# Second attention of a two-layer adaLN kernel: its output is turned by eight products with 128 adjacent stationary columns instead of sixteen with 64 strided ones

## The chip, the cores and the metric

One Trainium2 chip, eight cores. Every core runs the same program on a batch element of its own, and the cores exchange nothing. The time is the device time of the slowest core in microseconds (us).

## The reference, cut to what matters

Two layers, each of adaLN modulation, attention, and a feed-forward part (a mixture of experts in the first layer, FP4-quantized linears in the second). The change touches the attention of the second layer. With S = 512 positions, D = 128, H = 8 heads, and value vectors of the whole width D per head:

```
q = (xn @ Wq + bq).reshape(B, S, H, dk).transpose(0, 2, 1, 3)          # dk = 16
k = (xn @ Wk + bk).reshape(B, S, H, dk).transpose(0, 2, 1, 3)
v = (xn @ Wv + bv).reshape(B, S, H, D).transpose(0, 2, 1, 3)
p = jax.nn.softmax(scores, axis=-1)
att = jnp.einsum('bhst,bhtd->bhsd', p, v)
out = att.reshape(S, B, D, H).sum(axis=-1).reshape(B, S, D)
```

The last line doesn't bring the heads back beside their positions: it reinterprets memory. A row of the output belongs to one head and eight consecutive queries, and 16 numbers (a sum over groups of eight values) of each of the eight queries stand side by side in it. So the kernel folds `Wv` to 16 columns per head beforehand, and then has to lay the result of query 8s+r of a head at row s, columns 16r to 16r+15, of that head's 64 rows. The result is multiplied by a gate `ga` and added to `x`.

## The kernel before, in words

One core holds 512 positions as four blocks of 128 partitions. TensorE (PE) works through a list of tasks, `c_tasks`, in the second layer; ScalarE (ACT), VectorE (DVE) and GpSimd (POOL) walk the same list and do their share of each task, each in order. Semaphores tie them together. The tasks that matter here:

- `S` scores, whose row maxima DVE takes (L653); `MP` and `M`: the maxima are turned and added to the queries. `M` of the last pair of heads comes right after the first `OT` and is preceded by dummy products on a tile of zeros (L233, "keep"), which are there for PE's clock; `MP` on DVE stands behind DVE's part of that `OT`.
- `T`: scores again with keys on the partitions (L499), and their exponential by ACT (L595) into `c_pt`.
- `PV`: the weighted sum of values. Two groups g = 0, 1 of four heads; for each of four key blocks four products (L517), one per head, each with 32 stationary columns (16 values, a one whose product is the softmax sum, the rest zeros) and 512 queries moving. Head h lands on partitions 32h to 32h+31 of one PSUM bank, `pv`.
- After the last `PV` of a group ACT copies the bank to SBUF, `ot` (L606, 128x512). That is ACT's part of `("PV", g, 3)`.
- `OT`: two blocks a of 64 output partitions, and for each block eight residues r: the stationary side is `ot[:, r:S:8]`, 64 columns that lie 32 bytes apart, the moving side is 34 columns of `c_heads` (two heads t of the pair, 16 gates and a one each), which pick heads 2a and 2a+1 out of the four and multiply by the gate. Sixteen products (L533), each in fp32 and shown in the trace as two passes with a weight load each. DVE takes the reciprocal of the sums (L685) and multiplies (L687).
- `XT`, `GU`, `GV`, `TR`, `DN`: turning, gate product, up product, turning and down product of the FP4 part; `F1` and `FQ` are DVE's chains of normalization and quantization. `("XT", 0)` stands between the last `PV` and `("OT", 1)`; behind `("OT", 1)` come `GU 0`, `GV 0`, `GU 1`, `GV 1`, and then 24 dummy products ahead of `("XT", 1)`. On DVE the chain `F1` of the second half starts with group 1's output.

The order on ACT around the end of the second group is: last exponential, preload of the Silu table (L1537), copy to `ot`, copy of `f_xT` (L1083). On DVE it is: last steps of the first `F1` chain (L355 to L360), then its part of `("OT", 1)`.

The table `c_heads` is made by POOL in the mixture stage (L1443, L1447); the same memory serves as scratch (`sign`) for the gates' signs much earlier.

Of the kernel before, what the change touches and what calls it, by code (L numbers as in the profile page):

```python
# [10 lines left out]
ALU = mybir.AluOpType  # L11
# [22 lines left out]
class Attention:  # L34
# [8 lines left out]
    def __init__(self, name, heads, causal):  # L43
# [9 lines left out]
        self.scale = 1.0 / math.sqrt(self.dk)  # L53

        self.keep = {"HT": (22 if causal else 38) * BANK, "M": (3 if causal else 4) * BANK, "KB": (5 if causal else 2) * BANK, "K": 2 * BANK, "Q": BANK,
                     "S": [0] * self.tiles if causal else [2 * BANK, 0, 0, 0]}
# [7 lines left out]

        self.place = {k: (u, starts[u] + c) for u, unit in enumerate(self.units) for k, c in unit}

    def keys(self, q):
# [296 lines left out]
class AttentionPhase:  # L364
# [35 lines left out]
    def head_keys(self, h):  # L400

        return self.shared["head_keys"][:, h % HEAD_KEYS, :]

    KINDS = ("HT", "QB", "KB", "Q", "K", "V", "S", "M", "OT", "P1", "P2")

    def tensor(self, pe, kind, *k):
# [4 lines left out]
        if kind in self.KINDS:  # L411
# [29 lines left out]
            if kind == "OT":  # L441
                pe.wait_ge(sem["ot_ready"], sum(k) + 1)
            if kind == "P1":
# [58 lines left out]
        if kind == "PV":  # L502
            g, kb = k
            if kb == 0:
                self.slot("V", 0).wait_read(pe)
                wait_all(pe, w["vaug_ready"])

                wait(pe, sem["ot_ready"], g)
            u, c = att.place[kb]
            if att.causal:  # L510
                by_head = self.by_head(4 * g, u)
                pe.wait_ge(sem["masked"], TB * g + (TB // 2 + 4 if by_head else kb + 1))
            else:
                pe.wait_ge(sem["p_ready"], self.transposed(4 * g + 3, u) + 1)
            first = att.first_query(kb)
            for h in range(4):
                last = nc.tensor.matmul(pv[SPARE * h:SPARE * (h + 1), first:S], self.vaug[:, kb, 4 * g + h, :],  # L517
                                        pt[:, g % 2, h, c:c + S - first], start=kb == 0, stop=kb == TB - 1)
            if kb == TB - 1:
                last.then_inc(sem["pv_ready"], 1)  # L520
        if kind == "OT":
# [4 lines left out]
            else:  # L526

                if k[0] == 0:
                    wait_all(pe, w["heads_ready"])
                for a in range(2):  # L530
                    out = bank[64 * a:64 * (a + 1), 0:16 * (dk + 1)].rearrange("p (t r c) -> p r t c", t=2, r=8)
                    for r in range(8):
                        last = nc.tensor.matmul(out[:, r], ot[:, r:S:8], w["heads"][:, r, a, :, :],  # L533
                                                start=True, stop=True)
        if kind == "P1":
# [9 lines left out]
    def scalar(self, act, kind, *k):  # L545
# [52 lines left out]
        if kind == "PV" and k[1] == TB - 1:  # L598
            g = k[0]
            act.wait_ge(sem["pv_ready"], g + 1)  # L600
            if g:

                self.slot("OT", g - 1).wait_ready(act)
            for half in att.halves(g):
                part = slice(att.blocks(*half)[0] * P, (att.blocks(*half)[-1] + 1) * P)
                nc.scalar.activation(sh["ot"][:, part], sh["pv"][:, part], ACT.Copy).then_inc(sem["ot_ready"], 1)  # L606
        if kind == "P1":
# [5 lines left out]
    def vector(self, dve, kind, *k):  # L613
        nc, att, sh, w, sem = self.nc, self.att, self.shared, self.w, self.sem
        qs = sh["qs"]
        dk = att.dk
# [50 lines left out]
        if kind == "M":  # L667
            s = k[0]
            nc.vector.tensor_tensor(qs[:, s, :], qs[:, s, :].bitcast(F32), bank, ALU.add).then_inc(slot.read, 1)
        if kind == "OT":  # L670
            g = k[0]
# [511 lines left out]
def adaln_two_layers(nc, i, out):  # L1183
# [39 lines left out]
    with ExitStack() as ctx:  # L1223
# [42 lines left out]
        def layer_weights(n):  # L1266
# [5 lines left out]
        c["gamma"], c["beta"] = sb("c_gamma", [P, 1]), sb("c_beta", [P, 1])  # L1272
        c["heads"] = sb("c_heads", [P, 8, 2, 2, L1.dk + 1])

        sign = c["heads"][:, :, :, :, :].rearrange("p r a t c -> p (r a t c)")[:, 0:4 * D]\
            .rearrange("p (n d) -> p n d", n=4)
        a["hot"] = sb("a_hot", [P, L0.per])
# [8 lines left out]
        with ExitStack() as until_moe:  # L1286
# [13 lines left out]
            with ExitStack() as second:  # L1300
# [7 lines left out]
                fp4_weights = Fp4Weights(nc, ssb, sem, sh, f, moe.misc)  # L1308
        C.shared["pt"] = sb("c_pt", [P, 2, 4, L1.columns])
        fp4 = Fp4Phase(nc, sb, sem, sh, f, C)  # L1310

# [81 lines left out]
        def _(pool):  # L1393
# [45 lines left out]

            ones = sh["ident"][:, :].rearrange("p (t a c) -> p a t c", t=2, a=2)  # L1440
            gate = mods[:, 2, 2, :].rearrange("p (r d) -> p r d", d=L1.dk)
            for t in range(2):
                nc.gpsimd.tensor_tensor(  # L1443
                    c["heads"][:, :, :, t, 0:L1.dk],
                    ones[:, :, t, 0:L1.dk].unsqueeze(1).broadcast_to([P, 8, 2, L1.dk]),
                    gate.unsqueeze(2).broadcast_to([P, 8, 2, L1.dk]), ALU.mult).then_inc(ready["c_heads"], 1)
                nc.gpsimd.tensor_copy(c["heads"][:, :, :, t, L1.dk],  # L1447
                                      ones[:, :, t, L1.dk].unsqueeze(1).broadcast_to([P, 8, 2]))\
                    .then_inc(ready["c_heads"], 1)
# [253 lines left out]
```

## Time and profile before

| | us |
|---|---|
| median of 3 runs | 240.46 (240.34 to 243.31) |
| the profiled execution's own time | 239.39 |
| its span, slowest core (core 2) | 237.6 |
| spans of the eight cores | 233.1 to 237.6 |
| around the span (239.39 - 237.6) | 1.8 |
| PE busy / DVE busy / ACT busy / POOL busy | 217.3 / 155.0 / 108.3 / 52.8 |

The profile is of one execution. A row of its timeline gives start, duration, engine, line, output and inputs; rows of several instructions give the time from the first start to the last end. "PEld" is the weight load, which runs beside the products. "PEclk" is the clock granted to TensorE as a share of 2.4 GHz; 0.50 is its lower level of 1.2 GHz. All times below are on core 2 unless another core is named.

### The profile page before, as it was taken

The page shows a single profiled execution, that of the slowest core. Times are in us where ns is not written, and L with a number is a line of the kernel's source. Part 1 is how long each engine was busy: PE and PEld are TensorE (multiplying, and loading weights), DVE is VectorE, ACT ScalarE, POOL GpSimd, SP SyncE. Part 2 cuts the span into 40 slices and gives each one's busy share as a digit, 9 for nine tenths or more (in the row PEclk, how much of TensorE's full clock was granted, in tenths as well). Part 3 has the DMA queues.
Part 4 walks back from the last instruction along what each step waited for, and adds up shares of the span by engine and source line. Part 5 has one row for each costly group of instructions (what it writes and reads, how often), then busy time and mean ns, then how long its engine had stood idle before and what let it go on. Part 6 is the DMA issues. An engine that isn't in the chain of part 4 may idle for free.

```text
span 237.6 us, 3600 instructions; the slowest of 8 cores (233.1 to 237.6 us)
## 1 busy us (share of the span) xinstructions
PE 217.3 (91%) x1175; PEld 139.3 (59%) x1185; DVE 155.0 (65%) x483; ACT 108.3 (46%) x205; POOL 52.8 (22%) x68
## 2 busy tenths in 40 slices
PE   7998898989988898999999998999899998899894
PEld 3534575546644435888888888454545474275453
DVE  1458645757872673888986774954987745418983
ACT  2566648395765303524333333044078443731340
POOL 7100472213233326683640001220000001001000
PEclk9999659999999999999999999999999997997999
DMA  4798016000000072000000000000000000000001
GB/s 107 162 310 243 8 22 222 3 0 0 1 3 0 5 238 73 0 4 0 0 0 3 0 0 3 0 1 0 0 4 0 0 3 0 0 0 3 0 0 46
DMA packets 7072, 8.70 MB, mean 37 GB/s; under 512 B 2399, under 2 KB 5407, under 8 KB 7054
## 3 DMA queue, kind: packets, MB, share of 16 engines
q1 hardware_dynamic: 6334, 7.68, 11.2%
q10 hardware_dynamic: 720, 0.79, 1.4%
q8 instruction: 10, 0.16, 0.3%
q14 instruction: 8, 0.07, 0.1%
HBM read 8.20 MB, written 0.26 MB: 36 GB/s over the span
## 4 chain that ended last, share of the span: by engine, by line
PE 68%; ACT 12%; DVE 11%; issue 3%; DMA 2%; POOL 1%; another core or an unknown queue 0%; DVEq 0%; ACTq 0%; POOLq 0%
PE banks L776 14%; PE banks L793 9%; PE banks L499 7%; PE banks L233 7%; PE banks L517 6%; PE banks L481 6%; PE banks L463 4%; ACT a_pt L595 3%; PE banks L533 3%; ACT c_pt L595 2%; PE banks L485 2%; ACT head_keys L582 2%; DMA X<-in_x 2%; PE banks L525 1%; PE banks L1047 1%
## 5 line engine op out<-in xcount | busy, mean ns | idle before, releaser
L233 PE MATMUL banks<-zeros_bf 128*128 128x512 bf16 x165 | 41.8, 397 | 2.2 <-POOL zeros_bf L1407 1.4
L650 DVE CUSTOM_DVE_ANT_0 sums<-banks,mask 128x256 bf16<-128x256 f32 (+2 forms) x64 | 28.4, 488 | 13.3 <-PE banks L481 12.8
L481 PE MATMUL banks<-head_keys,qs 128*128 128x512 f32 (+2 forms) x96 | 36.4, 419 | 0.4 <-issue 0.4
L499 PE MATMUL banks<-qs,head_keys 128*128 128x512 f32 (+2 forms) x96 | 32.2, 391 | 4.1 <-ACT a_pt L595 1.7
L233 PEld LDWEIGHTS banks<-zeros_bf 128*128 128x128 bf16 x172 | 16.6, 102 | 21.2 <-issue 5.2
L499 PEld LDWEIGHTS banks<-qs,head_keys 128*128 128x128 f32 x96 | 17.0, 197 | 17.1 <-ACT a_pt L595 7.2
L595 ACT ACTIVATE a_pt<-banks 128x384 f32<-128x384 f32 (+1 forms) x48 | 23.6, 533 | 6.5 <-PE banks L499 5.9
L834 ACT ACTIVATE moe_silu<-banks 128x512 f32<-128x512 f32 (+1 forms) x24 | 14.1, 595 | 24.2 <-PE banks L776 21.0
L653 DVE TENSOR_REDUCE c_negmax<-banks 128x1 f32<-128x512 f32 x32 | 20.8, 685 | 5.9 <-PE banks L481 5.8
L793 PEld LDWEIGHTS banks<-w,moe_hid 128*128 128x128 f32 (+1 forms) x192 | 22.6, 191 | 1.8 <-issue 0.9
L481 PEld LDWEIGHTS banks<-head_keys,qs 128*128 128x128 f32 x96 | 17.7, 198 | 9.8 <-issue 7.5
L793 PE MATMUL banks<-w,moe_hid 128*128 128x128 f32 (+1 forms) x192 | 22.8, 275 | 0.7 <-ACT wdT L997 0.7
L595 ACT ACTIVATE c_pt<-banks 128x512 f32<-128x512 f32 x32 | 17.7, 600 | 10.9 <-PE banks L499 10.6
L904 DVE TENSOR_TENSOR moe_hid<-moe_silu,banks 128x512 f32<-128x512 f32 (+1 forms) x24 | 16.1, 679 | 10.0 <-ACT moe_silu L834 5.7
L776 PE MATMUL banks<-moe_y_high,w_high 128*128 128x512 f32 (+1 forms) x48 | 19.6, 409 | 0.3 <-ACT moe_y_high L821 0.3
L1404 POOL TENSOR_TENSOR w_low<-w_raw,w_high 128x704 fp32r<-128x704 f32 x8 | 13.5, 1701 | 28.7 <-DVE maxparts L665 19.8
L776 PE MATMUL banks<-moe_y_low,w_high 128*128 128x512 f32 (+1 forms) x48 | 19.1, 397 | 0.6 <-DVE moe_y_low L869 0.6
L776 PE MATMUL banks<-moe_y_high,w_low 128*128 128x512 f32 (+1 forms) x48 | 18.9, 394 | 0.0
L718 POOL TENSOR_SCALAR_AFFINE_SELECT a_pt<-a_pt 128x512 f32<-128x512 f32 x14 | 9.1, 664 | 29.8 <-ACT a_pt L595 29.8
L276 POOL TENSOR_TENSOR f_rstd<-f_mv,power 128x2 f32<-128x2 f32 x2 | 1.5, 728 | 60.6 <-DVE f_mv L267 60.6
L918 DVE SCALAR_TENSOR_TENSOR X<-banks,moe_share,X 128x128 f32<-128x128 f32 x32 | 9.0, 340 | 4.8 <-PE banks L793 4.8
L582 ACT ACTIVATE head_keys<-banks,a_hot 128x512 fp32r<-128x512 f32 x16 | 10.6, 698 | 3.1 <-PE banks L466 2.4
(216 smaller groups left out, 322.4 us busy)
## 6 DMA issues: line engine op xcount, KB each, us to landing
w_raw<-in_W1T SPq DMA_DIRECT2D x2, 704.0 KB, 7.2
w_raw<-in_W2T SPq DMA_DIRECT2D x2, 704.0 KB, 10.0
w<-in_W3T SPq DMA_DIRECT2D x2, 512.0 KB, 12.1
wv_wide<-in_Wv SPq DMA_DIRECT2D x1, 512.0 KB, 4.4
bv_wide<-in_bv SPq DMA_DIRECT2D x1, 512.0 KB, 5.2
a_pt<-in_wmod ACTq DMA_DIRECT2D x1, 384.0 KB, 9.2
w<-in_W3T SPq DMA_DIRECT2D x1, 384.0 KB, 13.2
X<-in_x SPq DMA_DIRECT2D x1, 256.0 KB, 4.1
```

Of the source, the lines that this page charges most:

```text
L233: self.nc.tensor.matmul(bank[:, 0:n], self.zeros[:, 0:P], self.zeros[:, 0:n], start=True, stop=True)
L481: last = nc.tensor.matmul(bank[:, c:c + att.keys(q)], qs[:, s, q * P:(q + 1) * P], self.head_keys(h)[:, 0:att.keys(q)], start=True, stop=True)
L499: last = nc.tensor.matmul(bank[:, c:c + S - first], self.head_keys(h)[:, kb * P:(kb + 1) * P], qs[:, s, first:S], start=True, stop=True)
L517: last = nc.tensor.matmul(pv[SPARE * h:SPARE * (h + 1), first:S], self.vaug[:, kb, 4 * g + h, :], pt[:, g % 2, h, c:c + S - first], start= ...
L582: last = nc.scalar.activation(out, slot.bank, ACT.Copy, scale=hot)
L595: nc.scalar.activation(sh["pt"][:, g % 2, h % 4, start:start + width], self.transposed_bank(n)[0][:, 0:width], ACT.Exp)\
L650: last = nc.vector.tensor_tensor_reduce(sums, bank[:, c:c + keys], sh["mask"][:, S - keys:S], 1.0, LOWEST, ALU.add, ALU.max, top)
L653: last = nc.vector.tensor_reduce(top, bank[:, c:c + keys], AX.X, ALU.max)
L776: last = nc.tensor.matmul(out[0:CH[c], n % 3, :], weight[:, k, col:col + CH[c]], y[:, :], start=p == 0, stop=p == 2)
L793: last = nc.tensor.matmul(self.down_bank(e, t)[:, t * D:(t + 1) * D], self.hid[0:CH[c], e % 2, c, t * P:(t + 1) * P], w["w3"][0:CH[c], c, ...
L834: nc.scalar.activation(self.silu[0:CH[c], n % 3, :], self.up[0:CH[c], n % 3, :], ACT.Silu)\
L904: nc.vector.tensor_tensor(self.hid[0:CH[c], e % 2, c, :], self.silu[0:CH[c], n % 3, :], self.gate[0:CH[c], n % 3, :], ALU.mult).then_inc(s ...
```

## The change

- `pv` now holds the even heads on partitions 0 to 63 and the odd ones on 64 to 127 (`place_of_sums`: heads 0, 2, 1, 3).
- The one copy of 128x512 becomes two of 64x512, a = 0 and a = 1. Each reads its 64 partitions of the bank with a step of eight elements (query 8s+r goes to residue r, place s), and writes to partitions 0 to 63 of a new SBUF tile `c_pairs` laid out as residue, a, 64 places. So for one residue the even head's 64 columns and the odd head's 64 columns are 128 adjacent ones.
- In group 0 ACT makes both copies, one behind the other. In group 1 ACT makes a = 0 and DVE a = 1; DVE's stands in its order at `("PV", 1, 3)`, behind the end of the first `F1` chain.
- `OT` is eight products, each with 64 partitions, 128 adjacent stationary columns and the same 34 moving columns, written to all 128 output partitions. `ot_ready` counts two copies per group, and `OT` and the next group's first `PV` wait for both.
- `c_heads` loses its dimension a: POOL's two products and two copies for it are half as wide. The scratch `sign` stays in the same memory.

```
+    def place_of_sums(self, h):
+
+        return h if self.causal else 2 * (h % 2) + h // 2
...
+    def residues(self, a):
+
+        return self.shared["pv"][2 * SPARE * a:2 * SPARE * (a + 1), :].rearrange("p (s r) -> p r s", r=8)
...
-                pe.wait_ge(sem["ot_ready"], sum(k) + 1)
+                pe.wait_ge(sem["ot_ready"], att.copies * (sum(k) + 1))
...
-                last = nc.tensor.matmul(pv[SPARE * h:SPARE * (h + 1), first:S], self.vaug[:, kb, 4 * g + h, :],
+                rows = SPARE * att.place_of_sums(h)
+                last = nc.tensor.matmul(pv[rows:rows + SPARE, first:S], self.vaug[:, kb, 4 * g + h, :],
...
-                for a in range(2):
-                    out = bank[64 * a:64 * (a + 1), 0:16 * (dk + 1)].rearrange("p (t r c) -> p r t c", t=2, r=8)
-                    for r in range(8):
-                        last = nc.tensor.matmul(out[:, r], ot[:, r:S:8], w["heads"][:, r, a, :, :],
-                                                start=True, stop=True)
+                pairs = sh["pairs"][0:2 * SPARE, :, :, :]
+                out = bank[:, 0:16 * (dk + 1)].rearrange("p (t r c) -> p r t c", t=2, r=8)
+                for r in range(8):
+                    last = nc.tensor.matmul(out[:, r], pairs[:, r, :, :], w["heads"][0:2 * SPARE, r, :, :],
+                                            start=True, stop=True)
...
+                for a in range(1 if g == att.groups - 1 else 2):
+                    nc.scalar.activation(sh["pairs"][0:2 * SPARE, :, a, :], self.residues(a), ACT.Copy)\
+                        .then_inc(sem["ot_ready"], 1)
...
+        if kind == "PV" and not att.causal and k == (att.groups - 1, TB - 1):
+            g = k[0]
+            dve.wait_ge(sem["pv_ready"], g + 1)
+            self.slot("OT", g - 1).wait_ready(dve)
+            nc.vector.tensor_copy(sh["pairs"][0:2 * SPARE, :, 1, :], self.residues(1))\
+                .then_inc(sem["ot_ready"], 1)
...
+        C.shared["pairs"] = sb("c_pairs", [P, 8, 2, S // 8])
```

## Rows read from the trace of the kernel before

**Rows 1.** Spans and mean granted clock of the cores
```profile
core 1: 236.0 us, clock 0.976
core 2: 237.6 us, clock 0.963
```

**Rows 2.** Chain that ended last, around the first and the second OT: start, us, what
```profile
192.87 3.54 PE banks L533 x32
...
209.85 3.61 PE banks L533 x32
213.46 1.47 PE banks L1047 x2
214.93 1.19 PE banks L1050 x2
```

**Rows 3.** Timeline, first OT: start, us, engine, line; in brackets idle before and releaser
```profile
191.81 0.60 ACT L606 ACTIVATE ot<-banks 128x512 f32<-128x512 f32 x1 [0.64 <-PE banks L517]
192.31 1.08 ACT L595 ACTIVATE c_pt<-banks 128x512 f32<-128x512 f32 x2
192.80 3.47 PEld L533 LDWEIGHTS banks<-c_heads,ot 128*64 128x64 f32 x32 [0.37 <-ACT ot L606]
199.55 2.28 ACT L595 ACTIVATE c_pt<-banks 128x512 f32<-128x512 f32 x4 [6.16 <-PE banks L499]
```

**Rows 4.** Timeline, weight loads of adjacent 128 columns in a row, elsewhere
```profile
94.58 1.08 PEld L807 LDWEIGHTS banks<-router,hT 128*128 128x128 f32 x8
78.89 0.97 PEld L540 LDWEIGHTS banks<-a_wo,hT 128*128 128x128 f32 x8 [0.41 <-ACT hT L611]
```

**Rows 5.** Weight loads grouped by shape: last numbers are busy us, mean ns
```profile
L533 PEld LDWEIGHTS banks<-c_heads,ot 128*64 128x64 f32 x64 | 6.9, 216 | 1.2 <-ACT ot L606 1.2
L517 PEld LDWEIGHTS banks<-c_pt,c_vaug 128*32 128x32 f32 x64 | 1.3, 107 | 4.1 <-issue 2.6 <-ACT c_pt L595 1.5
L463 PEld LDWEIGHTS banks<-parts,c_places 32*128 32x128 f32 x16 | 2.4, 183 | 2.7 <-issue 2.3 <-DVE c_negmax L653 0.4
L1066 PEld LDWEIGHTS banks<-wdT,f_hidT 128*128 128x128 f32 x16 | 2.1, 190 | 1.1 <-issue 1.1
```

**Rows 6.** ACT and DVE operations grouped by shape
```profile
L606 ACT ACTIVATE ot<-banks 128x512 f32<-128x512 f32 x5 | 3.0, 595 | 4.9 <-PE banks L517 4.9
L606 ACT ACTIVATE ot<-banks 128x256 f32<-128x256 f32 x2 | 0.7, 381 | 1.7 <-PE banks L517 1.7
L685 DVE RECIPROCAL rec<-banks 128x16 f32<-128x16 f32 x5 | 1.3, 257 | 9.0 <-PE banks L533 7.5 <-PE banks L525 1.5
L351 DVE RECIPROCAL fx_inverse<-fx_unit 128x16 f32<-128x16 f32 x2 | 0.5, 254 | 0.0
L1159 DVE COPY f_hidT<-banks 128x256 f32<-128x256 f32 x1 | 0.4, 425 | 0.6 <-PE banks L1057 0.6
```

**Rows 7.** Timeline, second OT and what follows it
```profile
208.26 0.42 DVE L360 SCALAR_TENSOR_TENSOR f_hn<-fx_z,fx_unit 128x256 f32<-128x256 f32 x1
209.21 0.58 ACT L606 ACTIVATE ot<-banks 128x512 f32<-128x512 f32 x1
216.21 0.52 DVE L1152 TENSOR_TENSOR f_hid<-f_silu,banks 128x352 f32<-128x352 f32 x1 [1.02 <-PE banks L1050]
223.19 0.44 PE L1041 MATMUL banks<-ident,f_hn 128*128 128x128 f32 x2 [0.48 <-DVE f_hn L360]
```

**Rows 8.** Stretches of core 2: busy PE, PEld, DVE, ACT, POOL, then PEclk, DMA, GB/s
```profile
195.60:196.40 0.80, 0.80 (x7) 0.73 (x8) 0.00 (x0) 0.00 (x0) 0.00 (x0) 0.74 0.00 0
212.40:213.20 0.80, 0.80 (x9) 0.80 (x8) 0.00 (x0) 0.00 (x0) 0.00 (x0) 0.91 0.00 0
```

**Rows 9.** Timeline of core 0: the same places, its clock at 1.00 after the first OT
```profile
191.73 3.58 PE L533 MATMUL banks<-c_heads,ot 128*64 128x34 f32 x32
207.72 3.61 PE L533 MATMUL banks<-c_heads,ot 128*64 128x34 f32 x32 [0.57 <-ACT ot L606]
```

**Rows 10.** Timeline of POOL: its next instruction after the table `c_heads`
```profile
145.57 0.73 POOL L1452 TENSOR_TENSOR wdT<-wdT,mods 128x256 f32<-128x256 f32 x1 [24.01 <-ACT wdT L997]
```

More of the change, by code:

```diff
@@ L53, in __init__ @@
         self.scale = 1.0 / math.sqrt(self.dk)
+        self.copies = 1 if causal else 2
         self.keep = {"HT": (22 if causal else 38) * BANK, "M": (3 if causal else 4) * BANK, "KB": (5 if causal else 2) * BANK, "K": 2 * BANK, "Q": BANK,
@@ L506, in tensor @@
                 wait_all(pe, w["vaug_ready"])
-                wait(pe, sem["ot_ready"], g)
+                wait(pe, sem["ot_ready"], g * att.copies)
             u, c = att.place[kb]
@@ L603, in scalar @@
                 self.slot("OT", g - 1).wait_ready(act)
-            for half in att.halves(g):
-                part = slice(att.blocks(*half)[0] * P, (att.blocks(*half)[-1] + 1) * P)
-                nc.scalar.activation(sh["ot"][:, part], sh["pv"][:, part], ACT.Copy).then_inc(sem["ot_ready"], 1)
+            if att.causal:
+                for half in att.halves(g):
+                    part = slice(att.blocks(*half)[0] * P, (att.blocks(*half)[-1] + 1) * P)
+                    nc.scalar.activation(sh["ot"][:, part], sh["pv"][:, part], ACT.Copy).then_inc(sem["ot_ready"], 1)
+            else:
+                for a in range(1 if g == att.groups - 1 else 2):
+                    nc.scalar.activation(sh["pairs"][0:2 * SPARE, :, a, :], self.residues(a), ACT.Copy)\
+                        .then_inc(sem["ot_ready"], 1)
         if kind == "P1":
@@ L614, in vector @@
         nc, att, sh, w, sem = self.nc, self.att, self.shared, self.w, self.sem
+        k = tuple(k)
         qs = sh["qs"]
@@ L1272, in adaln_two_layers @@
         c["gamma"], c["beta"] = sb("c_gamma", [P, 1]), sb("c_beta", [P, 1])
-        c["heads"] = sb("c_heads", [P, 8, 2, 2, L1.dk + 1])
-        sign = c["heads"][:, :, :, :, :].rearrange("p r a t c -> p (r a t c)")[:, 0:4 * D]\
-            .rearrange("p (n d) -> p n d", n=4)
+        turned_gates = sb("c_heads", [P, 16 * 2 * (L1.dk + 1)])
+        c["heads"] = turned_gates[:, 0:16 * (L1.dk + 1)].rearrange("p (r t c) -> p r t c", r=8, t=2)
+        sign = turned_gates[:, 0:4 * D].rearrange("p (n d) -> p n d", n=4)
         a["hot"] = sb("a_hot", [P, L0.per])
@@ L1438, in _ @@
             nc.gpsimd.tensor_copy(c["places"][:, :, :, :], c_places_raw[:, :, :, :]).then_inc(ready["c_places"], 1)
-            ones = sh["ident"][:, :].rearrange("p (t a c) -> p a t c", t=2, a=2)
+            ones = sh["ident"][:, 0:2 * SPARE].rearrange("p (t c) -> p t c", t=2)
             gate = mods[:, 2, 2, :].rearrange("p (r d) -> p r d", d=L1.dk)
             for t in range(2):
[L1443 to L1448, printed above, removed]
+                nc.gpsimd.tensor_tensor(c["heads"][:, :, t, 0:L1.dk],
+                                        ones[:, t, 0:L1.dk].unsqueeze(1).broadcast_to([P, 8, L1.dk]), gate, ALU.mult)\
+                    .then_inc(ready["c_heads"], 1)
+                nc.gpsimd.tensor_copy(c["heads"][:, :, t, L1.dk], ones[:, t, L1.dk:L1.dk + 1].broadcast_to([P, 8]))\
                     .then_inc(ready["c_heads"], 1)
```

## The prediction

> **What bounds the kernel now.** I read the cores first [rows 1]: the time is core 2's, 237.6 us, and the next ones stand at 236.0. Then the chain that ended last, for the stretch of the change only [rows 2]. TensorE carries it there, and both times the sixteen turning products of `OT` stand on it whole: 3.54 us and 3.61 us. The second time it goes on through the gate and up products (L1047, L1050), 1.47 and 1.19 us, and then to VectorE. So whatever shortens these products shortens the end, until something else is late; the rest of this text asks what is.
>
> Two views say why they are so long. The timeline has 32 weight loads in 3.47 us, each 217 ns [rows 3], so (3.47 - 0.22) / 31 = 0.105 us from one pass to the next. Loads of 128 adjacent columns elsewhere come at (0.97 - 0.19) / 7 = 0.111 us (L540, 128 columns moving) and (1.08 - 0.19) / 7 = 0.127 us (L807, only 8 moving, so nothing but the load can set it) [rows 4]. A strided load of 64 columns thus costs as much as an adjacent one of 128. The durations by shape say the same: 107 ns for 32 columns and 190 for 128, that is 0.86 ns per column and 79 fixed, and 135 would be due for 64; the trace shows 216 [rows 5].
>
> A rule of the Trainium skill speaks against the change here: "TensorE: Matmul & The Clock Gate", section "LDWEIGHTS (loading the stationary operand)", has a load's time go with its columns alone, 128 columns at 107 ns and so 64 at 53. By it 32 passes of 64 and 16 of 128 would take the same 1.7 us and nothing would be won. The trace disagrees for the strided loads, 105 ns each instead of 53, and agrees for the adjacent ones; the measurement decides.
>
> **The passes.** After: eight products, 16 passes, 128 adjacent columns each. Fifteen steps of 0.111 us and the last product's 0.29 us are 1.95 us; with steps of 0.105 it is 1.87, with 0.127 2.2. I take 1.95, since L540's moving side is nearest. The change from 3.61 is -1.66 us (-1.4 to -1.75), twice. Only 64 of 128 rows are loaded; no row shows 64, but 32 rows of 128 columns take 183 ns against 190 [rows 5], so I take no effect.
>
> **The copies.** A copy of 512 elements takes 595 ns and one of 256 takes 381 [rows 6]: 0.84 ns per element and 0.17 us fixed; the number of partitions has no part in it, so each new copy of 64x512 costs about as much as the old one of 128x512. Two pipelined ACT operations of 512 take 1.08 us [rows 3]. What no row shows at this size is a read of PSUM in steps of 32 bytes. Below, I see no reason for a gain. Above, the strided weight load is the nearest dear one: (216 - 79) / 64 = 2.1 ns per column against 0.86, 2.5 times, which makes a copy 0.17 + 512 x 0.84 x 2.5 = 1.24 us. But the reciprocal of the sums reads 16 elements of PSUM in steps of 68 bytes and takes 257 ns, against 254 for 16 adjacent ones [rows 6]; at 2.5 times its price would be some 20 ns up. It is the same kind of read (an engine's, from PSUM), so I take 0.6 us per copy and keep 1.24 for the range.
>
> The Trainium skill warns of this read: "Advanced Engine Details and Errata", section "Memory Cachelines", has lines of 8 bytes in PSUM and wants every two consecutive elements adjacent. It speaks of products, and the reciprocal's row doesn't bear it out for VectorE; by it the two copies would go towards the dear bound.
>
> *Group 0.* The old copy runs 191.81 to 192.41 and `OT` starts at 192.80, when PE is free of the scores ahead of it [rows 3]. Both new copies end at 191.81 + 1.08 + 0.01 = 192.90, so `OT` waits: +0.13 us. Dear: 191.81 + 2.3 = 194.1, +1.3. ACT's two exponentials behind the copies slip by 0.5 us (dear 1.9); ACT then idles for 6.16 us [rows 3], of which 1.7 go as `OT` gets shorter, so this costs nothing.
>
> *Group 1.* ACT's copy of a = 0 stays where it was, 209.21 to 209.79 [rows 7]. DVE's stands behind the `F1` chain, whose last step ends at 208.68 [rows 7], and waits for the last `PV`, done at 208.85. DVE copied 256 elements in 425 ns [rows 6]; 512 are some 0.69 us. It ends at 209.6, ahead of ACT's: 0. Behind it on DVE stands only its part of `OT`, which waits for PE anyway. Dear: 209.21 + 1.24 = 210.45, +0.65.
>
> **What is late next, first `OT`.** Behind it come reciprocal and product on DVE, `MP`, `M`, then `T` and its exponential. `MP` starts when DVE is through with `OT`'s part, so the gain of 1.66 passes on. On core 2 the granted clock falls to 0.50 before the products end: 0.74 over 195.60 to 196.40 puts it at 195.98, 3.1 us after the first pass [rows 8]. Cores 2, 4, 5 and 6 show that, the other four don't. Its price: first pass to first pass of the second `OT` takes 209.85 - 192.80 = 17.05 us on core 2 [rows 2, 3] and 207.72 - 191.73 = 15.99 on core 0 [rows 9], so 1.06. Not all of it need be this fall; I count 0.9, near what cores 4 to 6 show (16.8 to 16.95). With the sparse stretch cut to 1.95 us I expect no fall: -0.9 on core 2.
>
> **What is late next, second `OT`.** DVE runs through reciprocal, product, addition and statistics (213.49 to 215.18), then idles 1.02 us for `GV 0` [rows 7]. That product is late since the clock has fallen: 0.91 over 212.40 to 213.20 puts it at 213.06 [rows 8], and all eight cores show such a fall. Behind the new `OT` the two products before this wait take 2 x 0.59 us at full clock instead of 2.66 [rows 2] (0.59 is the step of the same products later, at full clock), so they are done 1.4 us after `OT`, and DVE comes for them at 1.75. If the clock holds the whole 1.02 goes. Does it hold? Half-idle work then reaches from the end of `PV` (208.85) over the turning of `XT 0` and the wait of 0.57 us to 211.8: 2.95 us where it was 4.6. I take that it holds.
>
> Further on, 24 dummies cover PE until `XT 1`, which waits for DVE, 0.48 us on core 2 [rows 7]. PE gets there about 1.4 us earlier by the full clock and DVE 1.02, so that wait grows to 0.9 or so and costs nothing.
>
> **Free edits.** POOL's narrower table is done earlier; its next instruction waits 24 us [rows 10], and without that cover it would only be shorter. The other row order of `pv` costs nothing: the same four products with 32 columns each. The first `PV` of group 1 waits for two copies, made ten microseconds before.
>
> **Sum on the profiled execution.** +0.13 - 1.66 - 0.9 - 1.66 - 1.02 = -5.1 us on core 2, 237.6 to 232.5. On a core without the first fall it is -4.2: core 1, next with 236.0 [rows 1], comes to 231.8, so core 2 stays the slowest. With 1.8 us around the span, 239.4 becomes 234.3. The median of the runs is 1.1 above the profiled time; the same difference gives 240.46 - 5.1 = 235.4.
>
> **The rivals.**
> - *The clock still falls.* For: PE is as thinly used as before in the new products, and on the second `OT` a wait of 0.57 us and a turning stand ahead; the slowest of eight cores counts, and one fall there is enough. Against: the sparse stretches shrink from 3.6 to 2.0 us and from 4.6 to 2.95, and the first didn't bring a fall even before on four cores. The 1.02 us stay, and perhaps some of the 0.9: 236.4 to 237.2, I say 236.5.
> - *The copies are dear.* At 2.5 times: +1.17 and +0.65, so 237.2. For: the strided weight load. Against: the reciprocal.
> - *Passes aren't shorter.* If half-filled loads of 128 columns keep a pass at twice 0.11 us (a load's whole 190 ns, not hidden behind the pass ahead, all on the same rows), 16 passes take 3.2 us. The products give 0.4 each, the clock falls as before: 239.7. This is also the case of the change not doing what it says. Against: L540 and L807 hide theirs.
> - *Slower.* One mechanism: ACT's strided PSUM read, twice in a row ahead of the first `OT` and once ahead of the second. With c for a copy they add 3c - 1.66 us (from 2c - 1.06 and c - 0.6). Against 3.3 us of shorter passes, with the clock's gains lost as PE waits, it turns at c = 1.66 us, 3.5 times the price per element. I find no row near that. At c = 2 us: 240.46 - 3.3 + 4.3 = 241.5.
>
> **How the numbers follow.** The forecast, 235.4: 0.52. Clock falls, 236.5: 0.24. Dear copies, 237.2: 0.12. Passes not shorter, 239.7: 0.08. Slower: 0.04. The range reaches up over the first three, 238.0, and down to 233.8 (steps of 0.105, and runs that lose more to the clock than the profiled one). A measurement of this kernel tells about 2% from no change, 4.8 us; the line is 235.65, right above the forecast. The forecast lies under it in rather more than half its cases, and some of the second with them: faster 0.46, within 2% 0.51, slower 0.03.
>
> **What would show it.** Right: 16 loads per `OT`, 64 rows by 128 columns, 0.11 us apart; ACT copies of 64x512 at 0.6 us; the second `OT` released by ACT, with DVE's copy done before; granted clock 1.00 through both; DVE without an idle microsecond before L1152's counterpart. Wrong: copies over 1 us, passes over 0.15 us, or PEclk 0.50 behind the second `OT` on the slowest core.

## The result, and the profile after

The changed kernel takes 237.25 us in the median of six runs (236.89 to 239.21), the kernel before 240.73 (239.51 to 243.31, six runs). The ratio is 0.9868, 95% interval 0.9835 to 0.9902: 1.3% less, 3.5 us, where 5.1 were forecast. The profiled execution took 237.23 us, with a span of 235.4 on its slowest core, core 6. Runs in which one die was disturbed are left out of all ratios.

The spans of the cores come first (span, mean granted clock), beside [rows 1]:

```profile
core 1: 235.1 us, clock 0.956
core 2: 231.7 us, clock 0.985
...
core 6: 235.4 us, clock 0.957
core 7: 231.5 us, clock 0.985
```

The mean clock of the slow cores is lower than any of [rows 1]. A shorter kernel at a lower clock: that is the first sign of where a part of the gain went.

Next the new products. This is the timeline of core 2 around the second `OT`, the counterpart of [rows 7]: start, duration, operation, idle time before it and its releaser.

```profile
205.86 0.69 DVE L692 COPY c_pairs<-banks 64x512 f32<-64x512 f32 x1 [0.30 <-PE banks L528]
206.10 0.57 ACT L622 ACTIVATE c_pairs<-banks 64x512 f32<-64x512 f32 x1
206.72 1.86 PEld L544 LDWEIGHTS banks<-c_heads,c_pairs 64*128 64x128 f32 x16 [0.80 <-ACT c_pairs L622]
206.72 1.97 PE L544 MATMUL banks<-c_heads,c_pairs 64*128 64x34 f32 x16 [0.56 <-ACT c_pairs L622]
...
209.94 0.48 DVE L1142 BATCH_NORM_STATS2 f_stats<-X 128x6 f32<-128x128 f32 x2
210.34 0.50 DVE L1176 TENSOR_TENSOR f_hid<-f_silu,banks 128x352 f32<-128x352 f32 x1
```

The products take 1.97 us instead of 3.61; DVE's copy (693 ns) ends at 206.55 and ACT's at 206.67, so DVE's is hidden; and the product of `GV 0`, L1176, starts with no idle time before it, where L1152 had waited 1.02 us. And this is core 1 around the first `OT`:

```profile
192.76 1.21 ACT L622 ACTIVATE c_pairs<-banks 64x512 f32<-64x512 f32 x2 [0.64 <-PE banks L528]
194.00 1.08 ACT L606 ACTIVATE c_pt<-banks 128x512 f32<-128x512 f32 x2
194.03 1.86 PEld L544 LDWEIGHTS banks<-c_heads,c_pairs 64*128 64x128 f32 x16 [0.65 <-ACT c_pairs L622]
195.93 1.04 PE L239 MATMUL banks<-zeros_bf 128*128 128x512 bf16 x4
197.14 1.06 PE L495 MATMUL banks<-identr,maxparts 128*128 128x128 f32 x4 [0.17 <-DVE maxparts L683]
```

Two copies take 1.21 us, two exponentials 1.08. `OT` starts 1.27 us after the first copy's start; before it was 192.80 - 191.81 = 0.99 [rows 3].

The clock on the same core (busy time of PE, PEld, DVE, ACT, POOL, then PEclk, DMA share, GB/s):

```profile
core 1: us, PE busy (x) PEld busy (x) DVE busy (x) ACT busy (x) POOL busy (x), PEclk, DMA share, GB/s
...
196.00:197.00 1.00, 0.97 (x4) 0.23 (x4) 0.90 (x4) 0.00 (x0) 0.00 (x0) 1.00 0.00 0
197.00:200.00 3.00, 2.60 (x7) 1.68 (x8) 1.77 (x7) 1.08 (x2) 0.00 (x0) 0.54 0.00 0
200.00:203.40 3.40, 3.11 (x10) 1.55 (x13) 2.64 (x10) 2.69 (x6) 0.73 (x1) 0.50 0.00 0
203.40:204.40 1.00, 1.00 (x8) 0.00 (x0) 0.00 (x0) 0.46 (x1) 0.00 (x0) 0.67 0.00 0
```

It holds through the products and the four dummies, falls to 1.2 GHz at `M` (at 197.2), and stays there until 204.05, through the scores of `T` for which PE waits on ACT's exponentials now and then. Before, core 2 fell at 195.98 inside the products and came back at 199.4 while the first scores of `T` ran, as this shows:

```profile
core 2: us, PE busy (x) PEld busy (x) DVE busy (x) ACT busy (x) POOL busy (x), PEclk, DMA share, GB/s
...
196.00:199.00 3.00, 2.67 (x12) 2.02 (x13) 0.98 (x4) 0.00 (x0) 0.00 (x0) 0.50 0.00 0
199.00:200.00 1.00, 0.74 (x2) 0.21 (x1) 0.99 (x2) 0.45 (x1) 0.00 (x0) 0.80 0.00 0
200.00:204.00 4.00, 3.15 (x14) 1.23 (x14) 3.34 (x14) 3.74 (x8) 0.73 (x1) 1.00 0.00 0
```

The slowest core of this execution, core 6, fell a second time, inside the second `OT`:

```profile
207.63 2.69 PE L544 MATMUL banks<-c_heads,c_pairs 64*128 64x34 f32 x16 [0.56 <-ACT c_pairs L622]
213.07 0.52 DVE L1176 TENSOR_TENSOR f_hid<-f_silu,banks 128x352 f32<-128x352 f32 x1 [1.02 <-PE banks L1074]
core 6: us, PE busy (x) PEld busy (x) DVE busy (x) ACT busy (x) POOL busy (x), PEclk, DMA share, GB/s
208.80:215.40 6.60, 6.60 (x17) 4.20 (x17) 2.95 (x11) 0.93 (x2) 0.73 (x1) 0.50 0.00 0
```

There the products take 2.69 us, and DVE waits the 1.02 us that the change was to save.

Three numbers per core, taken from the timelines, sort this out: when the first `OT` starts, from there to the second `OT` ("between"), and from there to the end ("tail"). A "fall" is a stretch at 1.2 GHz. In brackets how long it lasted in that part; a last one of up to 3.2 us at the very end, which every core has in both kernels, is left out.

```
            between                               tail
before      15.99-16.01 (4 cores, no fall)        27.7-28.0 (8 cores, 3.4)
            16.8-17.05  (4 cores, 3.4)
changed     14.38-14.39 (3 cores, no fall)        24.9-25.0 (7 cores, no fall)
            16.01-16.12 (5 cores, 6.8)            27.8      (core 6, 6.8)
```

On a core without a fall the change is worth 1.61 us between the `OT`s; on one with the long fall it is worth 0.7 to 1.0 against a fallen core of before, and nothing against an unfallen one. In the tail it is worth 2.8 us where the clock holds and nothing on core 6. Core 6 of the kernel before had the same fall at 171 us ahead of both `OT`s, and takes 236.0 us against 235.4 here: on this core, which falls at both `OT`s in either kernel, the whole change is worth 0.6 us.

### The profile page after: what moved, and what is told of

Its sections match the earlier page's. It is cut to its first block, busy times and chain, and to the rows that moved or that the text cites. A ratio compares the mean times of both kernels' runs of the same rounds, so it can differ in the third digit from the quotient of the medians.

```text
span 235.4 us, 3549 instructions; the slowest of 8 cores (231.1 to 235.4 us)
## 1 busy us (share of the span) xinstructions
PE 216.5 (92%) x1153; PEld 136.4 (58%) x1153; DVE 156.0 (66%) x484; ACT 109.0 (46%) x206; POOL 52.2 (22%) x68
## 4 chain that ended last, share of the span: by engine, by line
PE 74%; ACT 10%; DVE 10%; issue 3%; POOL 1%; DVEq 0%; ACTq 0%; POOLq 0%
PE banks L800 14%; PE banks L239 9%; PE banks L817 9%; PE banks L509 8%; PE banks L491 7%; PE banks L528 7%; PE banks L473 5%; ACT a_pt L606 3%; PE banks L544 2%; PE banks L495 2%; ACT head_keys L593 2%; PE banks L1071 2%; PE banks L1074 2%; PE banks L1617 1%; PE banks L476 1%
## 5 line engine op out<-in xcount | busy, mean ns | idle before, releaser
L239 PE MATMUL banks<-zeros_bf 128*128 128x512 bf16 x172 | 44.1, 401 | 1.4 <-POOL zeros_bf L1432 1.4
L509 PE MATMUL banks<-qs,head_keys 128*128 128x512 f32 (+2 forms) x96 | 33.5, 411 | 3.4 <-ACT a_pt L606 1.7
L509 PEld LDWEIGHTS banks<-qs,head_keys 128*128 128x128 f32 x96 | 17.8, 205 | 17.0 <-ACT a_pt L606 7.2
L928 DVE TENSOR_TENSOR moe_hid<-moe_silu,banks 128x512 f32<-128x512 f32 (+1 forms) x24 | 16.2, 680 | 9.9 <-ACT moe_silu L858 5.7
```

Source lines behind the costliest of these rows:

```text
L239: self.nc.tensor.matmul(bank[:, 0:n], self.zeros[:, 0:P], self.zeros[:, 0:n], start=True, stop=True)
L509: last = nc.tensor.matmul(bank[:, c:c + S - first], self.head_keys(h)[:, kb * P:(kb + 1) * P], qs[:, s, first:S], start=True, stop=True)
L928: nc.vector.tensor_tensor(self.hid[0:CH[c], e % 2, c, :], self.silu[0:CH[c], n % 3, :], self.gate[0:CH[c], n % 3, :], ALU.mult).then_inc(s ...
```

## Experiments

All comparisons are with runs of the kernel before on the same chip in the same session. The first question was whether the missing 1.6 us lie in that fall, or ahead of the first `OT`, which the changed kernel's cores reached later (191.4 to 194.2 us against 189.2 to 192.8).

**a_again.** The changed kernel, unedited.

> The changed kernel itself once more, as the measure for the others and for a second set of eight cores. My theory: the products and the copies give what their rows say (first pass to first pass of the two OTs 14.4 us where the clock stays up, 16.0 before), but on some cores the granted clock falls right behind the first OT's dummies and stays at 0.50 for 6.8 us instead of 3.4, which takes 1.65 us back, and the slowest core is one of these. Then again some cores at 14.4 us and others at 16.0 to 16.1 us between the OTs, nothing in between, and a time of 237.3. Rival: the shortfall of 1.6 us lies ahead of the first OT (the cores reached it 1.15 us later on average); then the mean time of reaching it is later than before's here too, by about 1 us.

Measured: 237.28 us, ratio 0.9871 (0.9852 to 0.9890). Between: 14.38 us on two cores, 16.01 to 16.12 on four, and 15.36 and 15.42 on two, whose low clock lasted 3.4 us: a value in between, which I had not expected. The first `OT` starts at 189.1 to 194.2, on average 191.5. The eighteen runs of before beside it show the same spread of the cores: in most of them the fastest core took 233.0 us and the slowest 238.7 to 238.9; the changed kernel's fastest took 228.9 and its slowest 235.1 to 235.9. So the core that nothing disturbs gains 4.1 us, the slowest 3.3. Some later starts come from earlier falls (at 25, 159 and 171 us) that both kernels have and that fall differently on the cores of each execution. One profile each can't exclude a small share of the change in them; the earliest core, with 189.1 us here and 189.2 before, speaks against it. So does sorted1 below: it has the code of the kernel before up to its first copy, and its cores reached the first `OT` at 191.8 on average, where the profile of before has 191.2, so a difference of that size comes without the change. That the low clock behind the first `OT` is the cause for the slow cores is tested by the next runs.

**t1.** One dummy ahead of each of the eight `T` tasks behind `M`.

```
+            if not att.causal and (h in (4, 5) and u >= 2 or h in (6, 7) and u <= 1):
+                sh["clock"].keep(pe, pv, BANK)
             wait(pe, sem["p_ready"], before)
```

> The changed kernel with one dummy product of 512 columns ahead of each of eight T tasks behind M, where PE waits for ACT's exponential. Clock theory: the long low stretch is cut (either no fall, 14.4 us between the OTs, or a fall of 3.4 us, about 15.3), so the slowest core wins 0.7 to 1.6 us: 235.7 to 236.6 against 237.3 for the changed kernel. Rival (shortfall ahead of the first OT, or the clock in this phase costs nothing since ACT bounds it): no difference, 237.3, or up to 1.7 us more if the eight dummies stand on the path (8 x 0.215).

Measured: 236.88 us, ratio 0.9871 (0.9831 to 0.9911), not told apart from the changed kernel. The dummies shorten the falls, but nothing is gained: all falls behind the first `OT` last 3.4 us instead of 6.8, but seven cores still take 15.83 to 15.94 us between the `OT`s, and the unfallen one 14.58, 0.2 more than without dummies. A short fall without them costs 1.0 us (15.4 in a_again), a long one 1.65. With them the short one costs 1.34, since a dummy then takes 0.65 us and stands on the path, as on core 0:

```profile
197.72 0.65 PE L239 MATMUL banks<-zeros_bf 128*128 128x512 bf16 x1
```

What the shorter fall gives back, the dummies take.

**m8.** Eight dummies between `OT` and `M` instead of four.

```
...
-"M": (3 if causal else 4) * BANK
+"M": (3 if causal else 8) * BANK
...
```

> The changed kernel with eight instead of four dummies between the first OT and M. They end about 1.7 us behind OT, M could start at 1.2 us, so each core pays 0.5 us. Clock theory: the fall comes later or not at all, the slow cores win 1.65 and pay 0.5: 236.2. If the fall only moves into the exponential phase behind: 237.8. Rival (clock without a part in it): 237.8.

Measured: 236.91 us, ratio 0.9879 (0.9834 to 0.9924). Between: 14.80 to 14.82 us on all eight cores, no fall at all there. So the fall behind the first `OT` can be filled away, for 0.42 us a core. But now, in this execution, six cores fall in the tail, 26.3 us instead of 25.0, and 14.8 + 26.3 is as much as 16.05 + 25.0. What the filling won at the first `OT` was lost at the second, and neither expected time came (236.2 and 237.8).

**t1_before.** The kernel before with t1's edit.

> The kernel before with the same eight dummies in the T phase. Clock theory: there the low stretch was 3.4 us and ended before the T phase, so the dummies find nothing to keep up: within 0.3 us of before, 240.5. Rival: the dummies by themselves are worth something whatever the OT does: 239 or less.

Measured: 240.74 us, ratio 1.0035 (1.0000 to 1.0070). Dummies alone give nothing; between the `OT`s 16.2 us without a fall (five cores), 17.2 to 17.3 with one (three).

**m8_ot2 and m6_ot2.** m8, and the same with six dummies, both with two more ahead of the second `OT`, in the wait for its copies.

```
             if kind == "OT":
+                if not att.causal and k[0] == 1:
+                    slot.wait_free(pe)
+                    sh["clock"].keep(pe, bank, 2 * BANK)
```

> The changed kernel with eight dummies between the first OT and M and two ahead of the second OT, in the 0.57 us in which PE waits for the copies. Clock theory: between the OTs 14.8 us on all cores as with eight dummies alone; the fall behind the second OT, which then took 1.35 us on most cores (26.3 us from it to the end instead of 25.0), goes as well: slowest core 1.2 us below the changed kernel's 235.4, time 236.0. Rival (what counts is the sparse products themselves, the wait ahead doesn't matter): the tail stays at 26.3 and the time at 236.9.

> The same with six dummies at M, which end 1.3 us behind OT, where M is ready at 1.2: 14.5 us between the OTs where no fall comes, 16.0 where one does. If six are enough: 235.6, the best. If not, as the changed kernel or up to 0.4 less: 236.9 to 237.3.

Measured: 236.66 us, ratio 0.9883 (0.9829 to 0.9938), and 236.30 us, ratio 0.9871 (0.9822 to 0.9920). Between: 14.8 and 14.39 us on all cores, so six dummies are enough and cost nothing. In the tail three cores of eight still fall in each (26.3 us) instead of six, 2.0 to 2.4 us behind the first pass. One such core is enough to set the time: by their ratios neither kernel is told apart from the changed one (0.9871), and the 1.3 and 1.7 us that I expected did not come. Filling the waits takes some falls away and not all.

**sorted1.** The other way to adjacent columns: the kernel before with its one copy sorted by residue. No pairing, no second copy.

```
+            if not att.causal:
+                nc.scalar.activation(sh["ot"].rearrange("p (r s) -> p r s", r=8),
+                                     sh["pv"].rearrange("p (s r) -> p r s", r=8), ACT.Copy).then_inc(sem["ot_ready"], 1)
+                return
...
-                        last = nc.tensor.matmul(out[:, r], ot[:, r:S:8], w["heads"][:, r, a, :, :],
+                        last = nc.tensor.matmul(out[:, r], ot[:, 64 * r:64 * (r + 1)], w["heads"][:, r, a, :, :],
```

> The kernel before with its one 128x512 copy sorted by residue (PSUM read 32 bytes apart, written adjacently), so that each of the sixteen products reads 64 adjacent stationary columns; nothing is paired. Stride theory: the columns' distance made the old passes slow; 32 passes of 64 adjacent columns come at 0.055 to 0.08 us each, 1.9 to 2.6 us per OT, and with one copy OT starts 0.28 us earlier than in the changed kernel: 237.0 to 237.5. Rival: an fp32 pass costs some 0.105 us whatever it loads, so only the number of passes counts: 3.5 us per OT as before, 240.5. The ACT copy: 0.60 us if the strided PSUM read is free on 128 partitions too.

Measured: 233.96 us, ratio 0.9757 (0.9690 to 0.9824), 1.1% below the changed kernel's ratio, with intervals that don't touch; the 237.0 to 237.5 us that I expected were missed by 3 us. Timeline of its core 6, first and second `OT`:

```profile
192.49 0.60 ACT L605 ACTIVATE ot<-banks 128x512 f32<-128x512 f32 x1 [0.64 <-PE banks L517]
193.48 1.74 PEld L533 LDWEIGHTS banks<-c_heads,ot 128*64 128x64 f32 x32 [0.36 <-ACT ot L605]
193.48 1.85 PE L533 MATMUL banks<-c_heads,ot 128*64 128x34 f32 x32
...
207.12 0.58 ACT L605 ACTIVATE ot<-banks 128x512 f32<-128x512 f32 x1
207.75 1.73 PEld L533 LDWEIGHTS banks<-c_heads,ot 128*64 128x64 f32 x32 [0.81 <-ACT ot L605]
```

The same 32 loads of 64 columns as in [rows 3], 138 ns each instead of 217, and (1.73 - 0.14) / 31 = 0.051 us apart instead of 0.105. So the old passes were slow by the distance of their columns alone; there is no floor per fp32 pass at 0.1 us. The copy with a step of 32 bytes takes 0.60 us, as the adjacent one. `OT` starts 0.99 us after its copy, as before, and takes 1.85 us, less than the eight paired products. And on all eight cores the clock holds through both: between 14.26 and 14.28 us, tail 24.84 to 24.88. Cores 2 and 5 stand for the eight:

```profile
core 2: us, PE busy (x) PEld busy (x) DVE busy (x) ACT busy (x) POOL busy (x), PEclk, DMA share, GB/s
188.00:198.00 10.00, 9.38 (x71) 5.01 (x69) 6.79 (x15) 4.70 (x9) 0.00 (x0) 1.00 0.01 2
205.00:216.00 11.00, 10.18 (x75) 5.67 (x72) 7.61 (x28) 3.89 (x8) 0.73 (x1) 1.00 0.01 1
core 5: us, PE busy (x) PEld busy (x) DVE busy (x) ACT busy (x) POOL busy (x), PEclk, DMA share, GB/s
188.00:198.00 10.00, 9.83 (x75) 5.55 (x74) 6.74 (x14) 3.91 (x8) 0.00 (x0) 1.00 0.01 2
205.00:216.00 11.00, 10.18 (x75) 5.29 (x68) 7.11 (x26) 4.26 (x9) 0.73 (x1) 1.00 0.01 1
```

I had not foreseen that, and it beats both kernels. Two things differ from the changed kernel's products in nearly the same time: 32 passes of 34 moving columns instead of 16, and 128 partitions deep instead of 64. The next two undo one each. A third difference, the one copy in place of two, they both leave as it is in the changed kernel.

**pairs_cols64.** The changed kernel's copies, but two products of 64 adjacent columns per residue.

```
+                for a in range(2):
+                    out = bank[64 * a:64 * (a + 1), 0:16 * (dk + 1)].rearrange("p (t r c) -> p r t c", t=2, r=8)
+                    for r in range(8):
+                        last = nc.tensor.matmul(out[:, r], pairs[:, r, a, :], w["heads"][0:2 * SPARE, r, :, :],
...
```

> The changed kernel's copies with sixteen products of 64 adjacent columns each (two per residue), 64 partitions deep, instead of eight with 128. By the sorted single copy's 0.052 us a pass, OT takes 1.85 us, as there, against 1.97. Moving columns theory (what keeps the clock is how many columns move through the array, twice as many here in the same time): no fall at and behind the two OTs, 14.3 us between them and 24.9 behind on all cores, slowest core 233.3, time 235.1. Rows theory (64 of 128 partitions is what starves it): falls as in the changed kernel, 16.0 us between the OTs on the slow cores, time 237.2.

**pairs_rows128.** The changed kernel's products over all 128 partitions, the lower half of the pairs zeroed once.

```
-                pairs = sh["pairs"][0:2 * SPARE, :, :, :]
+                pairs = sh["pairs"][:, :, :, :]
...
-                    last = nc.tensor.matmul(out[:, r], pairs[:, r, :, :], w["heads"][0:2 * SPARE, r, :, :],
+                    last = nc.tensor.matmul(out[:, r], pairs[:, r, :, :], w["heads"][:, r, :, :],
...
+                wait_all(act, w["heads_ready"])
...
+            wait_all(dve, w["heads_ready"])
...
+            nc.gpsimd.memset(C.shared["pairs"][:, :, :, :], 0.0).then_inc(ready["c_heads"], 1)
```

> The changed kernel's eight products with 128 columns, but over all 128 partitions: the lower half of the pairs is zeroed once by POOL and the table has zeros there already, so results are the same. OT takes 1.97 us as before. Moving columns theory: falls on the same places as in the changed kernel, slow cores at 16.0 us between the OTs, 237.2. Rows theory: the clock holds, 14.4 us on all cores, 235.3.

Measured: pairs_cols64 236.43 us, ratio 0.9833 (0.9764 to 0.9902); pairs_rows128 236.15 us, ratio 0.9848 (0.9786 to 0.9909); neither is told apart from the changed kernel. Neither expectation came true. The falls per profiled execution, at and behind each `OT`, on eight cores:

```
                passes x partitions   OT us   behind the first   behind the second
changed         16 x 64               1.97    5 (all 6.8)        1 (6.8)
a_again         16 x 64               1.97    6 (four 6.8)       3 (6.8)
pairs_cols64    32 x 64               1.85    1 (3.4)            5 (3.4)
pairs_rows128   16 x 128              1.97    3 (3.4)            3 (3.4)
sorted1         32 x 128              1.85    0                  0
```

Each undoing alone leaves 6 falls in 16 places, where the changed kernel had 6 and 9, so the count shows little. Where they begin and how long they last shows more. At the first `OT` the changed kernel had nine falls of 6.8 us, beginning 3.0 to 3.5 us behind the first pass, and two of 3.4, beginning 6.1 to 6.2 us behind it. With either undoing none of the long ones is left; the four falls begin 6.1 to 6.3 us behind the first pass and last 3.4. At the second `OT` the changed kernel's four began 1.0 us behind the first pass and lasted 6.8; the eight here begin 1.8 to 2.8 us behind it and last 3.4. The slowest core stays at 234.2 to 234.8 us with either, 233.0 in sorted1.

sorted1 has both undone and no fall. At the first `OT` its single copy, with a shorter wait ahead of the products, may have a part in that: two copies with 32 passes over 128 partitions were not run. At the second `OT` PE waits 0.56 to 0.57 us for the copies in all of these kernels, and there sorted1 has no fall against 5 and 3. So both differences change what the clock does in these traces, and neither alone ends the falls. How much each weighs can't be read from eight cores.

**sorted1_more.** sorted1, the Silu table's load behind the last copy, and three dummies ahead of the first `M`, where PE idled.

```
+                if k[0] == 0 and not att.causal:
+                    slot.wait_free(pe)
+                    sh["clock"].keep(pe, bank, 3 * BANK)
                 pe.wait_ge(sem["max_ready"], k[0] + 1)
...
-                if (kind, *k) == ("PV", L1.groups - 1, TB - 1):
-                    preload(3, ACT.Silu)
                 (fp4 if kind in FP4_KINDS else C).scalar(act, kind, *k)
+                if (kind, *k) == ("PV", L1.groups - 1, TB - 1):
+                    preload(3, ACT.Silu)
```

> The sorted single copy with two more edits: the load of the Silu table moved behind the last copy to SBUF (it stood right ahead of it, 1.3 us), and three dummies ahead of the first M of the second attention, where PE idled 0.7 us. The copy then waits for PV alone: second OT 0.3 us earlier (14.0 us between the OTs). The dummies should take away the fall at 170 to 173 us that most cores show, 6.8 us long and some 2 us dear: slowest core 230.2 to 231, time 232.0 to 232.8 against 234.0. If they only move the fall, 233.7.

Measured: 233.47 us, ratio 0.9740 (0.9689 to 0.9791), the lowest of all, though its interval overlaps sorted1's. Between the `OT`s 14.05 us on seven cores (one fell, 15.11), so the table's load was worth 0.21. The fall at 170 to 173 us is gone on all eight cores; six of eight had it in sorted1. The profiled spans are 227.9 to 231.1 us, with the two slowest delayed by falls at 24 and 159 us. So these products, which had no fall in 16 places in sorted1, have one in 16 here, 6.2 us behind the first pass and 3.4 us long. The median of six lies 0.7 above the 232.8 that I gave as the upper end, and above the profiled execution (232.89); in the other five runs the slowest core took 231.3 to 233.1 us at a mean clock of 0.971 to 0.978, so it had low stretches there too.

**split2.** The kernel before, its copy in two halves of 64 partitions, unsorted and in place.

```
-                nc.scalar.activation(sh["ot"][:, part], sh["pv"][:, part], ACT.Copy).then_inc(sem["ot_ready"], 1)
...
+                    nc.scalar.activation(sh["ot"][0:64, part], sh["pv"][0:64, part], ACT.Copy)
+                    nc.scalar.activation(sh["ot"][64:128, part], sh["pv"][64:128, part], ACT.Copy).then_inc(sem["ot_ready"], 1)
```

> The kernel before with the copy of the second attention made in two halves of 64 partitions, each adjacent in PSUM and kept on its own partitions. Theory: a copy's time goes by its 512 elements, so two take 1.08 us as two exponentials do, and the 1.21 us of the changed kernel's two come from their form (strided read, or partitions 64 up moved to 0 up). Rival: any two copies out of the same bank don't overlap: 1.21 here too. OT otherwise as before, 3.6 us.

Measured once, 240.17 us, which says nothing of the time; the row is what counts here. The rival is right; the second starts only when the first has ended, without sorting or moving:

```profile
191.85 0.59 ACT L609 ACTIVATE ot<-banks 64x512 f32<-64x512 f32 x1 [0.63 <-PE banks L517]
192.45 0.59 ACT L610 ACTIVATE ot<-banks 64x512 f32<-64x512 f32 x1
193.07 1.08 ACT L595 ACTIVATE c_pt<-banks 128x512 f32<-128x512 f32 x2
```

What the exponentials have that these copies lack is open: they read two banks, run over 128 partitions and compute another function. This was not tried apart.

## Why the prediction was right or wrong

The time lies in the stated range (233.8 to 238.0) and the direction is right, but the gain was forecast as 5.1 us and is 3.5. The measured 237.25 lies where the range reaches up over the rivals, and not where the forecast's own steps put it. By steps:

**The passes: right.** 0.111 us apart, 1.97 us per `OT` (1.95 forecast). The reading of the old loads, that the columns' distance makes them slow, is now shown by sorted1 and not only argued. What I failed to draw from it: if distance is the whole cost, 64 adjacent columns cost half as much as 128 and pairing isn't needed. I had the figure for it from the rows by shape (135 ns for 64, against 138 measured). The Trainium skill's rule that a load goes by its columns ("TensorE: Matmul & The Clock Gate", "LDWEIGHTS (loading the stationary operand)", 53 ns for 64) agrees with the trace once the columns are adjacent: 51 ns. I used it against the change and not for the better version.

**The copies: the price right, the overlap wrong.** 586 ns on ACT in the mean and 693 on DVE (595 and 690 taken), so the strided read of PSUM costs nothing here. The Trainium skill's rule for PSUM ("Advanced Engine Details and Errata", "Memory Cachelines"), that a pattern that isn't contiguous slows matmuls down and every two consecutive elements should be adjacent, had no counterpart in these reads by ACT and DVE at a step of 32 bytes. Two copies take 1.21 us and not 1.08, and the first `OT` starts 0.28 us later instead of 0.13 (the prediction's own times, 192.90 - 192.80, give 0.10).

**The second `OT`: right on most cores, wrong on the slowest.** Where the clock holds, on 12 of 16 profiled cores, the tail goes from 27.8 to 25.0, 2.8 us, of which 2.68 were worked out (1.66 and 1.02). On the other four it fell 1.0 us behind the first pass for 6.8 us, and the tail took 27.8 to 28.0 us as before: the whole 2.8 us were lost. The slowest core of both profiled executions, core 6, is one of them. "PEclk 0.50 behind the second OT on the slowest core" was the prediction's own sign of being wrong, and it came.

**The first `OT` and the clock: wrong, and here the forecast failed.** The step was "With the sparse stretch cut to 1.95 us I expect no fall: -0.9 on core 2". Falls came on 11 of 16 cores instead of 4 of 8. Nine of them lasted 6.8 us instead of 3.4. Counted from the first pass they began at 3.0 to 3.5 us, about where the falls of the kernel before began (2.9 to 3.8): before, that was inside the products or right behind them, and with the shorter products it is behind the dummies; the fall didn't go away. Between the `OT`s a fallen core goes from 17.05 to 16.05 us: 1.64 for the passes, and 0.6 lost to a longer fall where 0.9 were to be won. Together with 0.15 for the copies and 0.1 given back by the tail that is the 1.6 us: the sum for a core that falls there and holds in the tail is +0.28 - 1.0 - 2.8 = -3.5. The medians differ by as much. The two profiled executions by themselves differ by 2.2 us only (239.39 and 237.23), since the slowest core of the second fell at both `OT`s, and that of the first was delayed by 10.2 us of low clock at 25 us; so the sum stands beside the medians and is not read off one pair of cores. On a core that never falls in the changed kernel the forecast (-4.2) matches: 233.0 to 228.9.

The rival "the clock still falls" was the nearest (0.24, 236.5, with 237.2 as its upper end). Its reasons hold in part: PE as thinly used as before in the new products, one fallen core of eight being enough, and the second `OT`, where 4 of 16 cores fell. It didn't foresee longer falls at the first. Why the shorter products bring more falls, and longer ones, is shown only in part. Per microsecond the changed kernel makes about as many passes as the one before (16 in 1.97 us against 32 in 3.61), but over half the partitions; sorted1 makes twice as many (32 in 1.85) over all of them and had no fall (sorted1_more one in 16 places), and the table shows each half by itself. I had taken the length of the sparse stretch for all that counts and not what fills it. m8 shows that filling behind them removes the first fall, and that others then come at the second `OT`. That the fall's place ahead of the thinly used exponentials makes it long is consistent with t1, where eight dummies in that phase halve every fall behind the first `OT`, but wasn't tested by itself.

**The rest.** "Dear copies" and "passes aren't shorter" are excluded by the trace, "slower" with them. The view of the chain alone would not have shown the loss; the windows of all cores did.

## What to carry to other kernels

Where a stationary operand lies in steps, look at the load's time per column first, and let a copy that is made anyway do the sorting: here it cost nothing in time and halved the products. Don't buy fewer, wider products with an additional copy before asking what the narrow ones cost once they are adjacent. Where eight cores run and the slowest counts, read the granted clock of all cores, stretch by stretch, before and after a shortening: here falls that came more often and lasted longer took back a third of the forecast gain, filling one stretch brought falls in the next, and denser passes (32 over 128 partitions in 1.85 us) all but ended them.

## What the runs showed of the hardware

- Weight loads in fp32, 64 columns: 217 ns and 105 ns apart at a step of 32 bytes, 138 ns and 51 ns apart when adjacent.
- Reading PSUM at a step of 32 bytes cost ACT and DVE nothing over 512 elements (588 ns in sorted1 and 599 in sorted1_more against 595 on ACT; 693 on DVE, where 690 were worked out for an adjacent read from a copy of 256).
- Two ACT copies of 64 partitions out of one bank don't overlap (1.21 us in the changed kernel; 0.59 us each, 0.60 apart, in split2), two exponentials of 128 partitions out of two banks do (1.08).
- Behind the first `OT` a low clock for 3.4 us cost 1.0 us and one for 6.8 us 1.65 in the changed kernel: the second part lies where PE already waits for ACT now and then.
- Products that leave no gap on PE still differed in how they held the clock: 32 passes over 128 partitions in 1.85 us kept it on 31 of 32 places (sorted1 and sorted1_more), 16 passes over 64 in 1.97 us lost it on 15 of 32 (the changed kernel twice).
